# Attention output on its way to the residual: turned by VectorE and moved by transfers, instead of turned by TensorE

### Which function is being tuned?

```python
def layer0(x):                        # x: 32 x 512 tokens x 512
    h = relu(layernorm(x))
    q, k, v = h @ Wq + bq, h @ Wk + bk, h @ Wv + bv      # 8 heads of 64
    s = q k^T / 8 + where(adj == 0, -1e9, 0)
    return x + softmax(s) @ v         # per head, heads side by side
def layer1(x):
    h = relu(layernorm(x))
    return x + norm_adj @ (h @ W1) + b1   # norm_adj = adj * deg^-1/2 * deg^-1/2
```

### What does the change do?

- o_lower_half (ScalarE), o_add, normalise_out and add_pair (VectorE) and turn_out (TensorE) go. In their place, once per head, VectorE turns the whole PSUM bank in 32 x 32 blocks into `stage`; SyncE issues four transfers of it to `landed`, which sort the blocks to their partitions; GpSimd adds the HI and LO halves, multiplies by the inverted sums (both 128 x 256) and later adds the result to the residual (128 x 256).
- Two tables (MAKE_AT, ADD_AT) set the quarters in which GpSimd does this. Loads of the residual, the adding of bv and the steps of the second layernorm move by a quarter or more.
- Beginning: adjacency is scaled by four VectorE instructions in quarters 6 to 9 of the first graph, and its turns (A) and the projections K and Q of pair 1 stand in slots of ORDER that were empty in the first graph. Wv is loaded over Wk's raw tile, W1 in the first graph's quarter 21 and split in quarters 25 to 28.
- End: in the last graph the layernorm's result is written to `hn`, so adding b1 (add_bias) comes after it, and VectorE does the LO part of H1 instead of GpSimd.

```diff
-X1_STATS = (5, 5, 6, 6)
-X1_RSTD = 7
-X1_APPLY = (8, 8, 10, 11)
-X1_HI = (9, 9, 11, 12)
-X1_LO = (10, 10, 12, 14)
-X_STATS = (26, 27, 28, 29)
+X1_STATS = (6, 6, 7, 7)
+X1_RSTD = 8
+X1_APPLY = (9, 9, 10, 11)
+X1_HI = (10, 10, 11, 12)
+X1_LO = (11, 12, 12, 14)
+X_STATS = (25, 26, 28, 29)
+SCALE_ADJ = (6, 7, 8, 9)
+W1_LOAD, W1_SPLIT = 21, (25, 26, 27, 28)
-ADD_BV = (15, 18, 20, 22)
-ACC_LOAD = (11, 11, 13, 14)
+ADD_BV = (18, 20, 22, 25)
+ACC_LOAD = (12, 13, 13, 15)
-BEFORE = tuple(zip([("X", c, 0) for c in range(CB)] + [("K", 0, 0), ("Q", 0, 0)]
-                   + [("A", m, 0) for m in range(TB)] + [("V", 0, 0), ("V", 1, 0), ("K", 1, 0), ("Q", 1, 0)],
-                   (0, 1, 3, 4, 0, 1, 3, 4, 3, 4, 2, 0, 1, 2)))
+BEFORE = tuple(zip([("X", c, 0) for c in range(CB)] + [("K", 0, 0), ("Q", 0, 0), ("V", 0, 0), ("V", 1, 0)],
+                   (0, 1, 3, 4, 0, 1, 2, 0)))
+IN_FIRST = {("L", 0, -2): ("K", 1, 0), ("L", 1, -2): ("Q", 1, 0), **{("G", i, -1): ("A", i, 0) for i in range(TB)}}
...
-JOIN_LAG = (2, 2, 2, 2)
+MAKE_AT = (11, 15, 19, 22, 26, 30, 34, 37)
+ADD_AT = (18, 19, 21, 24, 28, 30, 34, 37)
...
+            def exchange_out(b, h):
+                sp.wait_ge(o_turned, HEADS * b + h + 1)
+                sp.sem_inc(sp_gate, 1)
+                need(sp, o_summed, HEADS * b + h)
+                for q in range(4):
+                    sp.dma_start(landed[:, q].rearrange("p i r -> p (i r)"),
+                                 stage[32 * q:32 * q + 32].rearrange("c b i r -> c b (i r)")).then_inc(o_landed, 16)
...
-            def turn_out(b, p):
-                pe.wait_ge(o_done, HEADS * b + 2 * p + 2)
-                for i in range(TB):
-                    mm = nc.tensor.transpose(o_bank[1][:, P * i:P * i + P], osum[:, p % 2, i], ident[:])
-                mm.then_inc(o_turned, 1)
...
-            def o_lower_half(b, h):
...
-            def o_add(b, h):
...
+            def turn_out(b, h):
+                dve.wait_ge(pv_done, HALVES * b + 2 * (h + 1))
+                nc.vector.sem_inc(dve_gate, 1)
+                need(dve, o_landed, 64 * (HEADS * b + h))
+                nc.vector.transpose(stage[:], o_bank[h % 2][:].rearrange("p (i c b) -> p b i c", i=TB, b=4)).then_inc(o_turned, 1)
...
-            def normalise_out(b, p):
-            def add_pair(b, p):
...
-            def add_attention(b, p):
-                pool.wait_ge(att_done, DIVIDED * b + divided(p) + 1)
-                pool.wait_ge(acc_biased, PAIRS * b + p + 1)
-                cols = slice(P * p, P * p + P)
-                nc.gpsimd.tensor_tensor(acc[:, :, cols], acc[:, :, cols], osum[:, p % 2], ALU.add).then_inc(att_added, 1)
+            def make_attention(b, h):
+                pool.wait_ge(o_landed, 64 * (HEADS * b + h + 1))
+                need(pool, att_added, HEADS * b + h - 1)
+                nc.gpsimd.tensor_tensor(att[:, h % 2], landed[:, 0:2], landed[:, 2:4], ALU.add).then_inc(o_summed, 1)
+                pool.wait_ge(rsums_done, PAIRS * b + h // 2 + 1)
+                pool.wait_ge(o_summed, HEADS * b + h + 1)
+                nc.gpsimd.tensor_tensor(att[:, h % 2], att[:, h % 2],
+                                        sums[:, h].unsqueeze(1).unsqueeze(3).to_broadcast([P, 2, TB, 32]),
+                                        ALU.mult).then_inc(att_made, 1)
+            def add_attention(b, h):
+                pool.wait_ge(att_made, HEADS * b + h + 1)
+                pool.wait_ge(acc_biased, PAIRS * b + h // 2 + 1)
+                to = acc[:, :, HD * h:HD * h + HD].rearrange("p i (q r) -> p q i r", q=2)
+                nc.gpsimd.tensor_tensor(to, to, att[:, h % 2], ALU.add).then_inc(att_added, 1)
...
+                    early = n == MAKE_AT[HEADS - 1] % GB
-                    if part_of:
+                    if part_of and not early:
                         pt_lo_part(*part_of)
...
+                    for done_head in heads_at(MAKE_AT, b, n, first):
+                        make_attention(*done_head)
+                    for done_head in heads_at(ADD_AT, b, n, first):
+                        add_attention(*done_head)
+                    if part_of and early:
+                        pt_lo_part(*part_of)
...
+            for table, what in ((MAKE_AT, make_attention), (ADD_AT, add_attention)):
+                what(BATCH - 1, HEADS - 1)
+            rstd(1, BATCH - 1)
             for t in range(TB):
                 add_bias(BATCH - 1, t)
-            rstd(1, BATCH - 1)
-            for t in range(TB):
-                h1_lo_part(BATCH - 1, t)
```

More of the change, by code:

```diff
@@ L82, with placed @@
 SCORE_BANKS, GROUP_BANKS = 3, 3
-def there(group, first, second, last):
-    return not (first and group[2] < 0) and not (second and group[2] < -1) and not (last and group[2] > 0)
+def placed(group, first, second, last):
+    if first:
+        group = IN_FIRST.get(group, group)
+    if last:
+        group = INSTEAD.get(group, group)
+    gone = (first and group[2] < 0) or (second and group[2] < -1) or (last and group[2] > 0)
+    return None if gone else group
 def bank_users(kind):
@@ L98, in bank_users @@
         for place, g in enumerate(ORDER):
-            if there(g, k[1], k[2], False):
+            g = placed(g, k[1], k[2], False)
+            if g:
                 had[place % GROUP_BANKS] = g
@@ L110, in quarters @@
     for place, g in enumerate(ORDER):
[L111 to L114, removed]
+        bank, room, g = place % GROUP_BANKS, len(parts(g)), placed(g, first, second, last)
+        mine = [(g, bank, had[bank], c, c == parts(g)[-1]) for c in parts(g)] if g else []
+        flat += mine + [None] * (room - len(mine))
+        if g:
             had[bank] = g
@@ L152, in head_after, with heads_at @@
     return since // TB if since % TB == 0 else None
[L155 to L167, removed]
-JOIN_LAG = (2, 2, 2, 2)
[L173 to L177, removed]
+MAKE_AT = (11, 15, 19, 22, 26, 30, 34, 37)
+ADD_AT = (18, 19, 21, 24, 28, 30, 34, 37)
+def heads_at(table, b, n, first):
+    return [(b - m // GB, h) for h, m in enumerate(table) if m % GB == n and not (first and m >= GB)]
 def ours(b, k, per, first):
@@ L240, in gnn_layers @@
         PTHI = sb("PTHI", [P, 2, 2 * TB, 4, 32], F32R)
-        osum = sb("osum", [P, 2, TB, P])
+        stage = sb("stage", [P, 4, TB, 32])
+        landed = sb("landed", [P, 4, TB, 32])
+        att = sb("att", [P, 2, 2, TB, 32])
         acc = sb("acc", [P, TB, DIM])
@@ L290, in gnn_layers @@
         exchanged = [sem(f"exchanged{s}") for s in range(4)]
-        o_lower, o_done = sem("o_lower"), sem("o_done")
-        o_turned, rsums_done, att_done, att_added, pair_added = (
-            sem(n) for n in ("o_turned", "rsums_done", "att_done", "att_added", "pair_added"))
+        o_turned, o_landed, o_summed, rsums_done, att_made, att_added = (
+            sem(n) for n in ("o_turned", "o_landed", "o_summed", "rsums_done", "att_made", "att_added"))
         acc_biased, res_ready = sem("acc_biased"), sem("res_ready")
@@ L302, in need @@
                 eng.wait_ge(s, count)
[L304 to L310, removed]
         def nth(group, b):
@@ L372, in batch @@
                         exchange(b, n // 2 + 1)
+                    done_head = ours(b, head_after(n, 0), HEADS, first)
+                    if done_head:
+                        exchange_out(*done_head)
                     for t in range(TB):
@@ L383, in batch @@
                         store_row(b - 1, LAST_STORE[n])
-                    if not first:
-                        load_acc(b, *[t for t in range(TB) if ACC_LOAD[t] == n])
+                    if first and n == ACC_LOAD[0]:
+                        sp.wait_ge(adj_scaled, TB)
+                    if first and n == W1_LOAD:
+                        sp.wait_ge(psum_ready["A"], TB)
+                        sp.dma_start(res[:], w1.rearrange("(c p) n -> p c n", p=P)).then_inc(w1_loaded, 16)
+                    load_acc(b, *[t for t in range(TB) if ACC_LOAD[t] == n])
+                    if first and n == 2:
+                        double_k(0, 1)
                     if n in K_DOUBLE and not (last and K_DOUBLE[n][1]):
                         double_k(b + K_DOUBLE[n][1], K_DOUBLE[n][0])
-            sp.wait_ge(w_split, 2)
-            sp.dma_start(res[:], wv.rearrange("(c p) n -> p c n", p=P)).then_inc(wv_loaded, 16)
             double_k(0, 0)
[L392 to L396, removed]
+            sp.dma_start(bv_rows[:], bv.partition_broadcast(P)).then_inc(rows_loaded, 16)
+            sp.dma_start(b1_rows[:], b1.partition_broadcast(P)).then_inc(b1_loaded, 16)
             exchange(0, 0)
@@ L403, in _ @@
             batch(BATCH - 1, last=True)
+            exchange_out(BATCH - 1, HEADS - 1)
             for n in range(TB):
@@ L458, in piece @@
                     for t in range(TB):
-                        mm = nc.tensor.transpose(psum[:, P * t:P * t + P], hn[:, t, P * i:P * i + P], ident[:])
```

(138 more changed lines are left out.)

33 lines of the change are left out of this document (9 added, 24 removed).

### What did one profiled run look like?

One profiled execution on the slowest core, in us unless ns is written; L12 is line 12 of the kernel. 1 busy time (PEld: TensorE's weight loads), 2 busy tenths in 40 slices (PEclk: granted clock), 3 DMA queues, 4 the chain that ended last, 5 costly groups with the idle time before them and its releaser, 6 DMA issues.

```text
span 2959.3 us, 58948 instructions
## 1 busy us (share of the span) xinstructions
PE 2888.1 (98%) x16400; PEld 2505.3 (85%) x16400; DVE 2546.2 (86%) x5490; ACT 2225.9 (75%) x4113; POOL 1909.1 (65%) x1127
## 2 busy tenths in 40 slices
PE   5899999999999999999999999999999999999996
PEld 4788888888888888888888888888888888888885
DVE  6888888888888888888888888888888888888883
ACT  4777777777777787778777778777777777777772
POOL 1566666776666676666676667666667666666763
PEclk8999999999999999999999999999999999999998
DMA  5565655665656666556666556656566656566652
GB/s 164 136 150 143 161 145 151 153 164 142 154 148 155 152 159 153 147 146 157 158 147 160 146 145 163 156 143 164 142 153 154 163 143 157 147 150 153 152 145 64
DMA packets 374716, 442.68 MB, mean 150 GB/s; under 512 B 44176, under 2 KB 306320, under 8 KB 374672
## 3 DMA queue, kind: packets, MB, share of 16 engines
q1 hardware_dynamic: 374672, 442.15, 59.5%
HBM read 72.88 MB, written 33.55 MB: 36 GB/s over the span
## 4 chain that ended last, share of the span: by engine, by line
PE 92%; DVE 2%; issue 1%; DMA 1%; SPq 1%; ACT 1%; POOL 1%; DVEq 0%; ACTq 0%; POOLq 0%
PE group_bank L415 57%; PE score_bank L471 15%; PE o_bank L495 15%; PE o_bank L505 2%; PE group_bank L459 2%; SPq L361 1%; DVE blocks L768 1%; DVE score_bank L758 1%; DMA PTLO<-blocks 0%; DMA KS<-KS 0%; POOL PTLO L986 0%; SPq L352 0%; DVE KS L735 0%; PE o_bank L415 0%; DVE stats L811 0%
## 5 line engine op out<-in xcount | busy, mean ns | idle before, releaser
L986 POOL TENSOR_TENSOR PTLO<-PTLO,PTHI 128x1024 fp32r<-128x1024 f32 x512 | 1232.4, 2407 | 764.7 <-ACT PTHI L605 763.9
L598 ACT ACTIVATE score_bank<-score_bank,nmin 128x512 f32<-128x512 f32 x1024 | 678.5, 663 | 421.5 <-DVE nmin L758 409.3
L758 DVE CUSTOM_DVE_ANT_0 score_bank<-score_bank,mask 128x512 f32<-128x512 f32 x1024 | 711.1, 695 | 239.3 <-PE score_bank L471 225.7
L768 DVE STREAM_TRANSPOSE blocks<-score_bank 128x512 f32<-128x512 f32 x1024 | 728.3, 711 | 63.5 <-ACT score_bank L598 58.3
L471 PE MATMUL score_bank<-KS,QS 128*128 128x512 f32 x2048 | 658.1, 403 | 29.8 <-DVE blocks L768 16.0
L605 ACT CAST PTHI<-PTLO 128x1024 fp32r<-128x1024 f32 x512 | 537.0, 1049 | 16.5 <-DMA PTLO<-blocks 9.6
L495 PE MATMUL o_bank<-PTHI,VS 128*128 128x256 f32 x2048 | 540.4, 286 | 6.5 <-POOL PTLO L986 6.4
L495 PE MATMUL o_bank<-PTLO,VS 128*128 128x256 f32 x2048 | 531.6, 281 | 0.0
L495 PEld LDWEIGHTS o_bank<-PTHI,VS 128*128 128x128 f32 x2048 | 388.0, 189 | 42.7 <-POOL PTLO L986 6.3
L495 PEld LDWEIGHTS o_bank<-PTLO,VS 128*128 128x128 f32 x2048 | 386.9, 189 | 31.8
L415 PE MATMUL group_bank<-AT,H 128*128 128x512 f32 x1524 | 400.7, 399 | 13.1 <-POOL H L980 13.0
(11 more groups left out here) (73 smaller groups left out, 3430.4 us busy)
## 6 DMA issues: line engine op xcount, KB each, us to landing
PTLO<-blocks SPq DMA_DIRECT2D x2048, 128.0 KB, 2.7
KS<-KS SPq DMA_DIRECT2D x256, 256.0 KB, 4.1
hn<-in_x_dram SPq DMA_DIRECT2D x128, 256.0 KB, 3.9
acc<-in_x_dram SPq DMA_DIRECT2D x128, 256.0 KB, 2.8
out_dram<-res SPq DMA_DIRECT2D x128, 256.0 KB, 2.6
blocks<-in_L_gnn_Wk_dram SPq DMA_DIRECT2D x1, 1024.0 KB, 8.2
res<-in_L_gnn_Wq_dram SPq DMA_DIRECT2D x1, 1024.0 KB, 10.8
acc<-in_adj_dram SPq DMA_DIRECT2D x1, 1024.0 KB, 10.6
```

Source lines behind the costliest of these rows:

```text
L598: nc.scalar.activation(scores[:], scores[:], ACT.Exp, scale=-1.0, bias=nmin[:, h, i:i + 1], accum_out=sums[:, h, i:i + 1]).then_inc(exp_do ...
L758: nc.vector.tensor_tensor_reduce(scores[:], scores[:], mask[:, i], 1.0, 3.4e38, ALU.add, ALU.min, nmin[:, h, i:i + 1]).then_inc(masked, 1)
L768: nc.vector.transpose(to[:, :, :, i % 2], score_bank[score_place(m)][:].rearrange("p (j c b) -> p b j c", j=TB, b=4)).then_inc(turned, 1)
L986: nc.gpsimd.tensor_tensor(PTLO[:, k % 4], PTLO[:, k % 4].bitcast(F32), PTHI[:, k % 2].rearrange("p m q r -> p q m r").bitcast(F32), ALU.su ...
```

### How fast was the old version?

| | |
|---|---|
| Time, median of 3 runs | 2961.87 us (2959.95 to 2962.81) |
| Profiled execution: time, span of the core | 2961.07 us, 2959.3 us |
| TensorE busy (PE) | 2888.1 us, 98% |
| VectorE busy (DVE) | 2546.2 us, 86% |
| ScalarE busy (ACT) | 2225.9 us, 75% |
| GpSimd busy (POOL) | 1909.1 us, 65% |
| Queue q1: bytes, share of 16 engines' span | 442.15 MB, 59.5% |
| VectorE's 32 x 32 turn of one PSUM bank (line 768, 128 x 512) | 711 ns each, x1024 |
| GpSimd's PTLO subtraction (line 986, 128 x 1024) | 2407 ns each, x512 |
| Longest wait of GpSimd, 600 to 2400 us | for ScalarE's PTHI, 452.0 us in 218 times |

### What happened to the run time?

The edit cost 6.7% of the run time.

| | before | after |
|---|---|---|
| Time, median | 2961.93 us (2959.95 to 2962.81) | 3160.66 us (3156.73 to 3162.37) |
| Ratio to before, 95% interval | | 1.0668 (1.0655 to 1.0681) |
| Span of the profiled execution | 2959.3 us | 3154.9 us |

The account below looks back on a forecast made before the run. The prediction took TensorE to bound the kernel where the change acts. Gains of 56 us (transposes), 8 us (beginning) and 2 us (end), less 5 us for new waits, gave 61 us, so 2901 us, range 2882 to 2934 us.

Parts of the forecast that it names:

- TensorE bounds the kernel, so what leaves it counts in full: Middle of the run: TensorE busy 89.99 of 90.00 us; removing four transposes per pair of heads wins 56 us.
- GpSimd's new list fits: GpSimd, each graph: three operations per head at 0.65 us, some 71 us of a period of about 88.
- The transfers add to the DMA share and land late; small new waits of 5 us: Output's transfers: 256 KB more per head, DMA share 0.62 before, exchange landing after 2.7 us, four issues on top; 5 us lost.
- The strongest way to a slower kernel: Every graph, GpSimd's wait for head 7's transfers stalls TensorE 2.5 us, 80 us in all: 2976 us; chance of slower 0.08.
- Beginning and end give 8 + 2 us: Beginning: projections and turns moved into empty slots, about 8 us; end: bias additions leave the chain, 2 us at most.

### Why was the prediction wrong?

It said 2901 us, with a range of 2882 to 2934 us, and the kernel took 3160.66 us. Point by point:

- **TensorE bounds the kernel, so what leaves it counts in full.** Right under its condition. With the output's transfers and SyncE's part in them left out, TensorE was busy 1800.00 of 1800 us and the kernel took 2886.69 us. Taking the four transposes per pair of heads away was estimated at 0.44 us x 128 = 56 us; measured are 89.43 - 87.37 = 2.06 us per graph, 66 us. The size was too small by 10 us; why a pair costs 0.51 us and not the 0.44 us of the chain was not tested.
- **GpSimd's new list fits.** Right. The three operations per head take 742, 615 and 738 ns where 0.65 us each was estimated; GpSimd was busy 82% of the time in the kernel without transfers, and TensorE did not wait. With the multiplication left out of the changed kernel the time fell by only 14 us (one run).
- **The transfers add to the DMA share and land late; small new waits of 5 us.** This is the step that failed: the term of 5 us measured 274 us, the difference to the same kernel with the output's transfers and their waits left out. The four transfers per head were priced as traffic and as landing time. Their issues were named, but only as something that comes on top of the landing, not as entries that hold up whatever stands behind them in SyncE's queue; the waits for VectorE's turn and for GpSimd's sum in that queue were not named at all. Traffic was not the cost: with the transfers shrunk to 4 packets each the kernel took 3156.12 us (one run), within 5 us of the changed kernel, whose own executions spread as much.
- **The strongest way to a slower kernel: GpSimd awaits head 7's transfers and passes the delay to the PTLO subtraction.** That the kernel could become slower was seen, the mechanism was another one. GpSimd does wait for them once per graph (51.1 us in 19 times within 1800 us), but TensorE's own wait for PTLO is 14.0 us in 1800 us, against 61.7 us for the doubling of K, which this rival did not name.
- **Beginning and end give 8 + 2 us.** Right under the same condition. Taking 32 times the time of a graph from the span leaves 2959.3 - 32 x 89.43 = 98 us before and 2882.7 - 32 x 87.37 = 87 us without transfers: 11 us won. In the changed kernel it is 3154.9 - 32 x 95.54 = 98 us, so this gain is lost there.

**The main cause of the 6.7% more time** is congestion of SyncE's one, ordered queue: the added entries make the exchange of the weights and the doubling of K, which stand behind them, come late. With the output's transfers and their waits left out the kernel took 2886.69 us instead of 3160.66 us. Of these 274 us:

- 128 us are the wait for GpSimd's sum of the head before, which holds the queue because `landed` has one buffer. With a second buffer the kernel took 3032.53 us instead of 3160.66 us.
- 121 us go when one transfer per head is issued instead of four while the waits stay (3032.53 to 2911.66 us). An issue takes 0.603 us, 32 of them 19.3 us per graph. The traffic of the three transfers is in these 121 us too; it was not measured by itself with two buffers.
- 25 us remain for the wait for VectorE's turn and the one transfer with its issue (2911.66 to 2886.69 us).

These shares hold in this order of taking away; they are not independent, as four tiny transfers per head that wait for no other engine, added to the kernel without the output's transfers, cost only 52 us.

On TensorE the loss has two forms. A graph of the changed kernel takes 95.5 us, 8.2 us more than the 87.4 us without transfers. Standing still is 95.5 x (1800 - 1702.55) / 1800 = 5.2 us of it. The other 3.0 us are slower work: the same 496 matmuls are busy 90.4 us instead of 87.4 us. About half of that is TensorE's clock, as stretches of after show (start and length, then PE, PEld, DVE, ACT, POOL, granted clock, DMA share, GB/s):

```profile
1535.00:1540.00 5.00, 5.00 (x26) 4.17 (x26) 4.38 (x10) 4.57 (x11) 2.40 (x1) 1.00 0.71 172
1540.00:1545.00 5.00, 2.53 (x12) 1.66 (x10) 1.18 (x2) 1.11 (x2) 2.00 (x2) 0.99 0.95 224
1545.00:1548.00 3.00, 2.83 (x12) 2.54 (x13) 3.00 (x7) 2.09 (x6) 2.98 (x2) 0.50 0.17 39
```

TensorE was busy 2.53 of 5 us, and then the granted clock was 0.50, which is 1.2 GHz of the full 2.4 GHz: four transposes took 1.12 us there and 0.60 us at full clock 8 us earlier. The Trainium skill, page "TensorE: Matmul & The Clock Gate", section "What's actually happening", names these two levels and the lower one as that of an engine that has idled; this trace agrees. Between 600 and 2400 us the trace of the changed kernel has 58.0 us at the lower clock, in which half the work is lost: 29 us, or 1.5 us per graph. The kernel before and the one without transfers have none. The other 1.5 us of slower work stay open. The clock is not all of it with a second buffer either: the granted clock was 1.00 there in these 1800 us, and the 496 matmuls were still busy 88.6 us per graph, 1.2 us more than without transfers. In all, 1 us of standing still came with about 0.6 us of slower work.

### What carries over to other kernels?

A transfer is an entry in an ordered queue before it is traffic. Before adding some, read what the queue that issues them waits for: time spent waiting for its next input is its slack, and each issue (0.6 us here for a transfer within the core, of 2 KB or of 64 KB) and each wait for a consumer is taken from it and handed to whatever stands behind. Where a new entry must wait for an engine that runs behind, give its target a second buffer, or put it on a queue on which nothing urgent follows (the latter was not tried here).

### What did the runs show that was not expected?

- The issue time hardly depends on the size within the core: 603 ns for 64 KB in 128 packets, 585 ns for 2 KB in 4 packets. The issue of a row of 256 KB to or from DRAM took less, 365 to 372 ns for the stores and the loads of the residual. The Trainium skill, page "DMA: Bandwidth & Descriptors", section "Issuing engines are not separate DMA queues", says that spreading DMAs over several engines saves only the issuing sequencer's time, which is usually small relative to the transfer. In this case that time was not small: 0.603 us of issue stand against a landing of 2.1 us, and four issues per head without any wait for another engine cost 52 us.
- 65 MB of additional traffic, all of it within the core, changed the time by 3160.66 - 3156.12 = 4.5 us, which is not more than the spread of the changed kernel's executions, with the DMA engines busy 0.66 instead of 0.56 of the time. The landing of the exchange took 2.7 us in the median with and without this traffic, as before the change.
- Issues and waits in one queue do not add up: four issues per head without waits cost 52 us, the wait for VectorE's turn with a single transfer 25 us, and the wait with four transfers 146 us.
